# Filling a broadcast tile in two halves of 64 partitions instead of sixteen stripes of 8

### Which function is being tuned?

```python
B, M, D = 512, 32, 16
x0 = e                                   # (B, M, D), gathered from 32 tables
xk = x0
outs = []
for W in (W0, W1, W2):                   # W0 (32, 32, 64), W1 and W2 (32, 64, 64)
    xk = relu(einsum('bmd,bhd,mhk->bkd', x0, xk, W))
    outs.append(sum(xk, axis=2))
z = concatenate(outs + [dense_ctx])      # (B, 208)
y = relu(relu(z @ W_top1 + b_top1) @ W_top2 + b_top2) @ W_top3
```

### What was edited?

x0 is stored with its 32 rows only. Each 1 MB load becomes two transfers of 64 partitions: the lower half reads fields 2g and 2g+1, the upper half fields 16+2g and 16+2g+1, so that all partitions of a transfer read the same 8 KB. The first half transfer of a chunk is itself cut in two: its first 32 partitions have an outermost dimension of 8, the other 32 go as the rest. The weights are loaded by four transfers from ScalarE's queue instead of 46 smaller ones from SyncE's, in the layout that goes with the halves.

```diff
-        x0_dram = nc.dram_tensor("x0_dram", (NCH, 2, ROWS, PAIR), f32, kind="Internal").ap()
+        x0_dram = nc.dram_tensor("x0_dram", (NCH, 2, M, PAIR), f32, kind="Internal").ap()
...
+        def x0b_loaded(p, g, c):
+
+            return 16 * (3 if (p, g) == (0, 0) else 2) * (c + 1)
...
-                sp.dma_start(x0_dram[c, p], x0_rows[K * p:K * p + ROWS, :]).then_inc(x0_stored[p], 16)
+                sp.dma_start(x0_dram[c, p], x0_rows[M * p:M * p + M, :]).then_inc(x0_stored[p], 16)
...
-                src = x0_dram[c, p, TG * g:TG * g + M, :].rearrange("(a s) n -> a (s n)", s=TG)
-                src = src.rearrange("a (o n) -> a o n", o=1).to_broadcast([P // STRIPE, STRIPE, TG * PAIR])
-                sp.dma_start(x0b[:, p, TG * g:TG * (g + 1), :].rearrange("p t n -> p (t n)"), src)\
-                    .then_inc(x0b_in[p][g], 16)
+                for half in range(2):
+                    fields = slice(half * NT + TG * g, half * NT + TG * (g + 1))
+                    src = x0_dram[c, p, fields, :].rearrange("(o m) n -> o (m n)", o=1)
+                    to = x0b[half * K:(half + 1) * K, p, TG * g:TG * (g + 1), :].rearrange("p t n -> p (t n)")
+                    if (p, g, half) == (0, 0, 0):
+
+                        eight = src.rearrange("o (e n) -> o e n", e=1).to_broadcast([1, M // 8, TG * PAIR])
+                        sp.dma_start(to[0:M, :], eight.to_broadcast([8, M // 8, TG * PAIR])).then_inc(x0b_in[p][g], 16)
+                        sp.dma_start(to[M:K, :], src.to_broadcast([K - M, TG * PAIR])).then_inc(x0b_in[p][g], 16)
+                    else:
+                        sp.dma_start(to, src.to_broadcast([K, TG * PAIR])).then_inc(x0b_in[p][g], 16)
...
-            def load_weights(w_sb, w, loaded):
-
-                fields = w.rearrange("(m a b) k -> a b m k", m=M, b=STRIPE)
-                for a in range(P // STRIPE):
...
-            load_weights(w1_sb, w1, w1_in)
-            load_weights(w2_sb, w2, w2_in)
...
+            for w_sb, w, loaded in ((w1_sb, w1, w1_in), (w2_sb, w2, w2_in)):
+                for half in range(2):
+                    act.dma_start(w_sb[half * K:(half + 1) * K, :, :],
+                                  w[half * NT * K:(half + 1) * NT * K, :].rearrange("(t h) k -> h t k", h=K))\
+                        .then_inc(loaded, 16)
```

More of the change, by code:

```diff
@@ L32 @@
 TG = 2
-ROWS = M + M // 2
-STRIPE = P // 16
-W_LOADS = sum(1 + (2 * a + NT > M) for a in range(P // STRIPE))
 NG = NT // TG
@@ L146, in cin_tower @@
         parts_t = sb("parts_t", [P, COLS], bf16)
-        x0_rows = sb("x0_rows", [P, PAIR])
+        x0_rows = sb("x0_rows", [2 * M, PAIR])
         x_pool = sb("x_pool", [P, 2, PAIR])
@@ L307, in _ @@
                 if i >= AHEAD:
-                    sp.wait_ge(x0b_in[(i - AHEAD) // NG][(i - AHEAD) % NG], 16)
+                    sp.wait_ge(x0b_in[(i - AHEAD) // NG][(i - AHEAD) % NG], x0b_loaded(*divmod(i - AHEAD, NG), 0))
                 load(0, p, g)
@@ L352, in phase @@
                         pool.wait_ge(acts_out[p], 3 * c + layer + p)
-                    pool.wait_ge(x0b_in[p][t // TG], 16 * (c + 1))
+                    pool.wait_ge(x0b_in[p][t // TG], x0b_loaded(p, t // TG, c))
                     k = count.pool[ph, t]
@@ L414, in save_x0 @@
                 act.wait_ge(spread_done, 2 * c + p + 1)
-                act.activation(x0_rows[K * p:K * p + ROWS, :], q_ps[0:ROWS, :], ACT.Copy).then_inc(x0_rows_done, 1)
+                act.activation(x0_rows[M * p:M * p + M, :], q_ps[0:M, :], ACT.Copy).then_inc(x0_rows_done, 1)
             def squares(c, p, tiles=range(NT0)):
@@ L431, in squares @@
                         act.wait_ge(x0_rows_done, 2 * c + p + 1)
-                        act.activation(layer0_z(n, first)[0:M, :], x0_rows[K * p:K * p + M, :],
+                        act.activation(layer0_z(n, first)[0:M, :], x0_rows[M * p:M * p + M, :],
                                        ACT.Square).then_inc(z_a_made, 1)
@@ L657, in chunk @@
                         if count.vector[ph, TG * (t // TG)] == k:
-                            dve.wait_ge(x0b_in[p][t // TG], 16 * (c + 1))
+                            dve.wait_ge(x0b_in[p][t // TG], x0b_loaded(p, t // TG, c))
                         dve.wait_ge(z_v_free, c * VN + k + 1)
@@ L669, in _ @@
             dve.wait_ge(spread_done, 1)
-            dve.tensor_copy(x0_rows[0:ROWS, :], acc[0:ROWS, :, :].rearrange("p n c -> p (n c)")).then_inc(x0_rows_done, 1)
+            dve.tensor_copy(x0_rows[0:M, :], acc[0:M, :, :].rearrange("p n c -> p (n c)")).then_inc(x0_rows_done, 1)
             dve.wait_ge(z_a_free, RING_A + NT0)
@@ L797, in _ @@
                     spread_to(first_q[3], 3, 0).then_inc(q_ready, 1)
-            pe.wait_ge(w1_in, 16 * W_LOADS)
-            pe.wait_ge(w2_in, 16 * W_LOADS)
+            pe.wait_ge(w1_in, 32)
+            pe.wait_ge(w2_in, 32)
             chunk(0, FIRST, False)
```

### What does the profiler show before the change?

How to read it: one execution, slowest core, us unless ns; L and a number is a source line. 1 busy time by engine, 2 the same in 40 slices (tenths; PEclk the granted TensorE clock), 3 DMA queues, 4 the chain that set the end, 5 groups by cost and what they waited for, 6 DMA issues and landing times.

```text
span 469.3 us, 4583 instructions
## 1 busy us (share of the span) xinstructions
PE 347.2 (74%) x1417; PEld 101.5 (22%) x1428; DVE 307.6 (66%) x263; ACT 166.6 (36%) x222; POOL 266.0 (57%) x194
## 2 busy tenths in 40 slices
PE   0037469575798796745999797658999967579997
PEld 0032012121322222101322231112223311113233
DVE  3432484593848997438997587259997944569940
ACT  1055325242436244602635344305445461012113
POOL 3777765489478878235678883453822214347620
PEclk9999759899799999998999898777999995789999
DMA  7405999999359999993089999990199999940200
GB/s 140 68 6 110 212 210 209 212 226 229 91 115 216 217 217 219 223 215 68 1 177 216 220 219 217 223 215 1 31 223 223 223 223 223 223 96 2 67 1 0
DMA packets 22633, 73.09 MB, mean 156 GB/s; under 512 B 11188, under 2 KB 13752, under 8 KB 14360
## 3 DMA queue, kind: packets, MB, share of 16 engines
q1 hardware_dynamic: 16120, 70.63, 69.1%
q0 software_dynamic: 4096, 1.06, 2.2%
q10 hardware_dynamic: 2400, 1.19, 1.1%
HBM read 71.29 MB, written 1.57 MB: 155 GB/s over the span
## 4 chain that ended last, share of the span: by engine, by line
DMA 42%; DVE 13%; PE 12%; issue 10%; POOL 7%; ACT 6%; another core or an unknown queue 6%; SPq 4%; DVEq 0%; POOLq 0%; ACTq 0%
DMA x0b<-x_dram 38%; DVE z_v L660 8%; PE acc L729 7%; SPq L256 3%; POOL rows L341 3%; POOL z_g L367 2%; DVE features L600 2%; DMA rows<-table,ids_sb 2%; ACT parts L403 2%; PE q_ps L827 2%; POOL z_g L356 2%; ACT parts L475 1%; ACT x_ps L444 1%; DVE rows L583 1%
## 5 line engine op out<-in xcount | busy, mean ns | idle before, releaser
L660 DVE TENSOR_TENSOR z_v<-x_ps,x0b 128x1024 f32<-128x1024 f32 x197 | 229.6, 1218 | 83.3 <-DMA x0b<-x_dram 69.2
L729 PE MATMUL acc<-z_v,w_sb 128*64 128x512 f32 x808 | 218.2, 655 | 51.6 <-DVE z_v L660 47.4
L356 POOL TENSOR_TENSOR z_g<-x_pool,x0b 128x1024 f32<-128x1024 f32 x59 | 140.3, 2391 | 137.2 <-DMA x0b<-x_dram 61.2
L341 POOL DMA_INDIRECT rows<-table,ids_sb x96 | 92.2, 960 | 29.3 <-issue 26.1
L729 PEld LDWEIGHTS acc<-z_v,w_sb 128*64 128x64 f32 x808 | 55.8, 145 | 197.2 <-DVE z_v L660 99.0
L729 PE MATMUL acc<-z_g,w_sb 128*64 128x512 f32 x236 | 69.5, 675 | 34.0 <-POOL z_g L356 33.8
L444 ACT ACTIVATE x_ps<-acc 64x512 f32<-64x512 f32 x58 | 33.1, 570 | 87.3 <-PE acc L729 86.8
L367 POOL DMA_INDIRECT z_g<-table,ids_first x32 | 32.8, 1024 | 15.4 <-issue 9.4
L444 ACT ACTIVATE x_pool<-acc 64x512 f32<-64x512 f32 x64 | 37.9, 592 | 1.8 <-DVE x_ps L630 0.9
L729 PE MATMUL acc<-z_a,w_sb 128*64 128x512 f32 x140 | 36.2, 611 | 0.0
L729 PEld LDWEIGHTS acc<-z_g,w_sb 128*64 128x64 f32 x236 | 15.7, 146 | 75.5 <-POOL z_g L356 55.6
(11 more groups left out here) (57 smaller groups left out, 134.2 us busy)
## 6 DMA issues: line engine op xcount, KB each, us to landing
x0b<-x_dram SPq DMA_DIRECT2D x64, 1024.0 KB, 29.0
x_dram<-x_rows SPq DMA_DIRECT2D x8, 192.0 KB, 2.5
rows<-table,ids_sb POOLq DMA_INDIRECT x96, 9.0
w_sb<-w SPq DMA_DIRECT2D x18, 32.0 KB
z_g<-table,ids_first POOLq DMA_INDIRECT x32, 2.6
x0b<-w_top SPq DMA_DIRECT2D x1, 512.0 KB, 3.8
x0b<-w ACTq DMA_DIRECT2D x1, 256.0 KB, 4.7
x0b<-w_t ACTq DMA_DIRECT2D x1, 256.0 KB, 5.2
```

What stands on the lines that cost most here:

```text
L341: pool.indirect_dma_start(rows[:, f, :], None, table, bass.IndirectOffsetOnAxis(ids_sb[:, f:f + 1], 0)).then_inc(gathered, 16)
L356: pool.tensor_tensor(z_g[:, k % RING_G, :], x_pool[:, p, :], x0b[:, p, t, :], ALU.mult).then_inc(z_g_made, 1)
L660: dve.tensor_tensor(z_v[:, k % RING_V, :], x_ps[:, p, :], x0b[:, p, t, :], ALU.mult).then_inc(z_v_made, 1)
L729: last = pe.matmul(acc[grp * K:(grp + 1) * K, p, :], w, z[:, grp * GRP:(grp + 1) * GRP], start=start, stop=stop)
```

### How long did it take before?

| | before |
|---|---|
| median of 3 runs | 472.62 us (470.88 to 476.83) |
| the profiled execution | 471.12 us |
| its span | 469.3 us |
| TensorE matmul busy | 347.2 us (74%) |
| VectorE busy | 307.6 us (66%) |
| GpSimd busy | 266.0 us (57%) |
| ScalarE busy | 166.6 us (36%) |
| share of the chain that ended last: DMA x0b<-x_dram | 38% |
| DMA traffic | 73.09 MB, mean 156 GB/s |
| mean granted TensorE clock | 0.916 |

### Did it help?

Slower: a run takes 0.59% more time than it did.

| | before | after |
|---|---|---|
| median | 471.95 us (20 runs, 469.18 to 476.83) | 474.48 us (20 runs, 471.09 to 477.79) |
| ratio to before | | 1.0059, 95% interval 1.0034 to 1.0085 |
| span of the profiled execution | 469.3 us | 473.4 us |
| TensorE matmul busy | 347.2 us | 352.8 us |
| DMA, mean of the span | 156 GB/s | 153 GB/s |

The 38 us that were forecast did not come.

The account below looks back on a forecast made before the run. The prediction took the transfers filling x0b to bound the kernel, held by their shape; 27 us from three chunks and about 11 from the first, 38 off 472.6, gave about 435 us, range 418 to 480.

Parts of the forecast that it names:

- The 38 us that were forecast: Whole kernel: 27 us from three chunks and about 11 from the first, off 472.6 us.
- x0b's loads bound the kernel: Transfers filling x0b: 217 to 224 GB/s with engines fully busy, some 76 us of a 102 us cycle, held by transfer shape.
- a lag of one half transfer between two groups of eight engines: x0b loads: eight engines start late, both halves are written at once, 290 GB/s, sixteen loads in 58 us instead of 76.
- the extra issues at zero: x0b load issue: the second issue per group counted as zero, because issue was far ahead of landing.
- the lag of one half is lost at once: x0b loads: the engines' offset vanishes and time stays near 472 us; chance of within 2% given as 0.17.
- 9 us less in each of three chunks: Three chunk cycles: 93 us each instead of 102, together 27 us, since TensorE work and layer hand-offs stay.
- 11 us less in the first: First chunk: about 11 us saved, because its loads also bound it.
- the rival, 515 us: x0b loads: engines reading the same 8 KB drop to 190 GB/s, 12 us longer per chunk; chance of slower 0.17.

### Why was the prediction wrong?

**The main cause of the measured outcome.** The loads of x0b set the pace of every chunk, and their rate did not change: 217 to 224 GB/s before, 212 to 221 after. An 8 KB packet takes 613 ns before and 607 after (medians), where 309 ns is what it takes at best. With all 128 partitions in one transfer from one 8 KB piece, which leaves the fields of the upper half out of the result, packets fell to 309 ns, the rate rose to 406 GB/s, and the kernel took 417.8 us instead of 469.8. The change didn't touch what doubles the packets. What that is no run shows. It is not the bytes that are read, since the kernel before with one source row stayed at 221 to 222 GB/s. That two engines at a time meet at the destination is theory A, the author's estimate from 613 ns beside 309.

**That x0b's loads bound the kernel, and not the engines as such: right.** This was read from their 220 GB/s at a full DMA share, beside an ordinary load with 290 GB/s by division. The 417.8 us above show both.

**That a lag of one half transfer between two groups of eight engines would let them write both halves at once: this step failed.** To make the lag, the change sends the first 32 partitions of a chunk over eight engines only (the lead), so that these should fall four packets behind. The prediction said that "eight write the lower half while eight write the upper one", and counted on the 290 GB/s of the ordinary loads from this. No row of before shows that writing both halves at once gives that rate; it was the author's estimate, and it needs the engines that slow each other to stand on the two sides of the lag. With the change they don't seem to. Taking the lead out left 474.1 us. Moving it to the second group, behind transfers that are already queued, gave 479.2 us and still 220 GB/s. With the lead there and only the source of each half written as 16 x 4 copies of the row instead of 64 copies, the rate went to 361 GB/s and the time to 424.3 us. So a lag works, and not with the source that the change has. Theory P, that with 64 copies both engines of a pair lead or both follow, fits these times, but which partitions an engine has and which other it meets was not shown: no record names the engine of a packet.

**A second fault lay in the lead itself.** The second transfer is issued about 0.9 us after the lead. By the packet times the other eight engines start their first packets 0.8 to 1.2 us after those of the lead, and the lag that is left is about 0.3 us instead of the 1.24 us of four packets at 309 ns. So it would have been too short even with the other source: with 16 x 4 copies and the lead left where the change has it, the kernel took 465.0 us, at 238 GB/s in the second chunk. The prediction priced the extra issues at zero since issue was "far ahead of landing". That holds for the loads as a whole (in the kernel after, 25.5 us from issue to landing in the median), but not for a chunk's first transfer, whose whole purpose is a time of 1.2 us. The prediction named a case of its own, that "the lag of one half is lost at once" and the time stays near 472 us. That is near the measured 474.5 us, and most of the lag was lost, but it is not the whole cause, since the lead behind a full queue brought nothing either.

**From the rate to the time: the total nearly, two of its terms not.** The sum went from loads at 290 GB/s, 58 us per chunk, to 9 us less in each of three chunks, 11 us less in the first, and 435 us in all. The kernel of 424.3 us tests it. Its loads took 57.7, 59.1 and 49.0 us in the last three chunks (288 to 342 GB/s over a whole chunk, 361 in the 20 us from 150 us on), instead of 79.2, 79.3 and 76.2, so 290 GB/s and 58 us were right for two of them. The chunks gained more than 9 us: 11 and 14 us for the first two of these three cycles, and 22 us from the last x0 store to the end. In the 102 us from 237 us on, TensorE was busy 90.5 us, against 83.3 before. The first chunk gained nothing (the next chunk's x0 store came at 132.96 us, before at 132.08), though it gained 8 us in the kernel of 417.8 us. So a total near the predicted 435 is in part luck: the first chunk's term was too large and the others too small.

**That all engines reading one row would slow the loads (the rival, 515 us): wrong.** Before, a transfer reads sixteen different pieces; which engine read which is in no record. The kernel before, with all stripes reading the same 8 KB, which leaves the other fields out of the result, took 469.3 us at 221 to 222 GB/s. The rival's own sum was loose too: 12 us in each of four chunks is 48 us, 520 us and not 515.

**The 0.6%.** In the last chunk, where VectorE waits for the groups one by one, they land 4.81 us apart instead of 4.70, and the chunk's loads take 78.4 us instead of 76.2. That is about the 2.5 us measured. The lead is not the reason, since without it the ratio is 1.0094 (1.0056 to 1.0131) against 1.0059 (1.0034 to 1.0085). Both other kernels with two transfers of 64 copies per group, without the lead and with it in the second group, also take 78.0 to 78.4 us there, and the kernel before with one source row, which has one transfer, 76.4. That a load is now two transfers, each with its own end, is thus the likely cause, but it wasn't tried by itself.

### What carries over to other kernels?

When the DMA engines are fully busy and move clearly less than another load of the same kernel reaches per busy time (here 220 GB/s against 290), look at the packet times. If they are twice the shortest of the same size (here 613 ns against 309), try other forms of the transfer before changing sizes or what is read. The form in which a broadcast source is written (128 copies, or 16 x 8), at equal bytes and places, was worth 51 us here (469.3 against 417.8); through what, no record shows. The trick that sets engines apart in time paid here only with the source as 16 x 4 copies (424.3 us against 479.2 with 64), did little unless it stood behind transfers already queued (424.3 us against 465.0), and seems to get lost where a load waits for the one two before it (223 GB/s in the first chunk).

### What did the runs show of the hardware that was not expected?

- The form of a repeated source decided the rate of a load: 128 partitions from one 8 KB piece ran at 406 GB/s with the source as 128 copies (417.8 us), and at 221 GB/s as 16 x 8 copies (469.3 us).
- Two separate transfers to the lower and the upper 64 partitions reached 361 GB/s together in the kernel of 424.3 us, in which eight engines are given four packets more; that they are then half a group behind and write the other half no record shows. With 64 copies instead of 16 x 4 they moved 220 GB/s.
- Sixteen engines that read the same 8 KB of DRAM at the same time were not slowed by it: 406 GB/s, with packets at the 309 ns that is the best of any run.
- The slow packets did not get faster by themselves: before and after, they stayed near 600 ns for the whole 76 to 79 us of a chunk's loads, but for the first few (from 3 us on, the medians of stretches of 8 us are 575 to 625 ns).
